# Two key tiles computed together at the start, three warm-up products, and U for tile 8 in another place

## The chip, the cores and the metric

The kernel runs on the 8 cores of one Trainium2 chip. Each core takes one of the 8 sequences of the input on its own; the cores share nothing but the memory system. The metric is the time on the device in microseconds (us), that of the slowest core. Within a core five engines work side by side and wait for each other through semaphores: TensorE (PE: matrix products; PEld is its loading of the stationary operand), VectorE (DVE), ScalarE (ACT), GpSimd (POOL), and SyncE (SP), which here issues most of the transfers. Each engine takes its own instructions strictly in the order in which they are written.

## The reference

For each sequence `x` (2048 tokens x 512), all in fp32:

```python
q = softmax(x @ Wq, axis=-1)
k = softmax(x @ Wk, axis=-2)                    # over the tokens
ctx = k.T @ (x @ Wv) / sqrt(32)
y = (q @ ctx) / 512 @ Wo + bo
x1 = layernorm(x + y)
w = clip(round(kernel / s), -8, 7) * s          # s = max(abs(kernel)) / 7
out = layernorm(x1 + x1 @ w + bias + (x1 @ a) @ b)   # a: 512 x 16, b: 16 x 512
```

## The kernel before

**Tiling.** The 2048 tokens are 16 tiles of 128 (`TILES`), the 512 features 4 chunks of 128 (`CH`). Every fp32 operand of a product is held in two pieces, a rounded high one (`HI`, ScalarE's copy) and the rest (`LO`, VectorE's subtraction). A product of one tile with a 512 x 512 matrix is 12 instructions: for each of 4 chunks high by high, high by low, and low by high, 512 columns each, all added up in one bank of PSUM. `product` writes them (lines 927, 930 and 933 of the trace). `xp` holds the pieces of the transposed input, `wk` those of Wk.

**Stages.** (1) Loads; K(t) = x(t) Wk for the 16 tiles, written to `keys`, with a running maximum in `kmax`; between K(3) and K(7) the four steps VO(m), which multiply Wv by Wo. (2) Q(t) = x(t) Wq and its softmax; G = exp(K)^T x over all tiles; M = G (Wv Wo), normalised. (3) Attention A(t), first layernorm (Y, N1), and the turning of x1 over memory: W1(t) (VectorE turns 32 x 32 blocks, ScalarE issues the store), L1(t) (SyncE loads), T(t) and Tlow(t) (pieces, ScalarE and GpSimd). (4) The feed-forward product F(t): 8 instructions (line 1071) and a ninth (line 1075) that multiplies the low-rank part; then Z(t) (VectorE), its statistics, N2(t) and the store of the output.

**The low-rank part.** U(t), for even t, makes x1 a for the tiles t and t+1 (8 instructions, line 1053, TensorE). Uhigh(t) (ScalarE, line 600) and Ulow(t) (VectorE, line 689, `wq<-bank,wq 16x256`) take it out of PSUM into pieces, and line 1075 of F(t) waits for Ulow(t).

**What sets the order.** One function, `walk`, calls the steps of the whole program in one fixed sequence; each engine runs through it and takes the steps that it has a part in. So moving a call in `walk` moves it on every engine that takes part in the step. SyncE's `setup` issues the loads in one queue: tile 0 of the transposed input (256 KB), the four chunks of Wk (256 KB each), tile 1 (256 KB), tiles 2 and 3 in one transfer (512 KB), two of the four parts of Wv and Wo (512 KB each), tiles 4 to 7 (1 MB), the other two parts, Wq (1 MB), and the rest. X(t) makes the two pieces of input tile t, WK(c) those of chunk c of Wk. `warm` multiplies `kmax`, which is zero then, `WARM` times: products of 384 columns in plain fp32, each recorded as two instructions (line 943). K(0) waits for each chunk of Wk in turn, high piece and low piece; K(1) needs all four chunks and tile 1.

In steps A to F of the third stage a table `FED` says which F(t) runs with which A(s); the last turn of that loop is s = 16 (`TILES`), after which only F(7) to F(15) are left.

## Time and profile before

| | |
|---|---|
| time, median of 3 runs (lowest to highest) | 257.42 us (257.26 to 257.47) |
| the profiled execution: its time | 256.55 us |
| the profiled execution: span of its slowest core (core 2) | 254.0 us |
| spans of the 8 cores | 252.3 to 254.0 us |
| busy, core 2: TensorE, VectorE, ScalarE, GpSimd | 245.7, 178.6, 122.8, 83.9 us |

The profile page is of the slowest core, the trace has all eight. The profiled execution took 256.55 us, of which 254.0 lie between the first and the last instruction; 2.55 us lie around them. A row of a timeline gives start, duration, engine, line, operation, output and inputs, shape, count, and in brackets how long the engine had been idle before and what ended that. The ends of products are modelled by the profiler, so successive products overlap in it; what counts is the distance from start to start.

### The profile page before, as it was taken

What the parts mean: (1) busy time and instruction counts of PE and PEld (TensorE: products, weight loads), DVE (VectorE), ACT (ScalarE), POOL (GpSimd) and SP (SyncE); (2) the same over time, 40 slices, a digit from 0 to 9 for tenths busy, and PEclk for the clock granted to TensorE, in tenths of its full rate; (3) what the DMA queues carried; (4) which work ended last, traced back from release to release, by engine and by line L of the source; (5) the groups of instructions that cost most, each with busy time, mean ns of one, the idle gap of its engine ahead of it and who ended that gap; (6) DMA issues with size and microseconds to landing.
All of it is one profiled execution on the core that took longest, in us unless ns stands there. A gap on an engine that the chain in (4) does not pass through costs nothing.

```text
span 253.3 us, 3462 instructions; the slowest of 8 cores (252.3 to 254.0 us)
## 1 busy us (share of the span) xinstructions
PE 245.9 (97%) x1105; PEld 201.2 (79%) x1105; DVE 178.6 (71%) x337; ACT 123.0 (49%) x219; POOL 83.6 (33%) x149
## 2 busy tenths in 40 slices
PE   7999999999999999999999999999999999999991
PEld 4587888888888888888888888888888888887881
DVE  3554568696567597777765557767978787798884
ACT  4543555633574567766554322445334454446641
POOL 1000223000052242343320001135457675767852
PEclk9999999999999999999999999999999999999999
DMA  7999999431004214323220202567546566455533
GB/s 173 278 336 298 293 247 338 139 94 67 0 0 132 66 51 128 82 85 84 65 55 8 80 2 78 153 184 185 171 118 193 158 159 188 138 170 152 200 124 126
DMA packets 32418, 35.48 MB, mean 140 GB/s; under 512 B 3376, under 2 KB 19888, under 8 KB 32400
## 3 DMA queue, kind: packets, MB, share of 16 engines
q1 hardware_dynamic: 27792, 26.88, 38.0%
q10 hardware_dynamic: 4608, 8.39, 8.6%
q8 instruction: 8, 0.13, 0.3%
q14 instruction: 10, 0.08, 0.2%
HBM read 22.68 MB, written 12.58 MB: 139 GB/s over the span
## 4 chain that ended last, share of the span: by engine, by line
PE 75%; DVE 7%; POOL 6%; ACT 4%; issue 4%; DMA 2%; ACTq 1%; SPq 0%; POOLq 0%; DVEq 0%
PE bank L930 16%; PE bank L933 15%; PE bank L927 15%; PE bank L1001 6%; PE bank L1000 6%; PE bank L999 6%; PE bank L1071 4%; POOL xp L512 3%; DMA keys<-in_Wk 2%; DVE moments L855 2%; DVE x_turned L786 2%; POOL stats L519 2%; ACT rows L669 2%; PE bank L949 2%; PE bank L950 1%
## 5 line engine op out<-in xcount | busy, mean ns | idle before, releaser
L502 POOL TENSOR_TENSOR keys<-keys,kmax 128x512 f32<-128x512 f32 x16 | 20.8, 1297 | 60.7 <-DVE xnp L689 24.2
L1071 PE MATMUL bank<-wk,xp 128*128 128x512 f32 (+1 forms) x136 | 32.1, 378 | 0.0
L1071 PEld LDWEIGHTS bank<-wk,xp 128*128 128x128 f32 x136 | 24.4, 188 | 4.6
L669 ACT ACTIVATE rows<-rows,stats 128x512 f32<-128x512 f32 x16 | 13.1, 817 | 29.7 <-POOL stats L524 28.4
L927 PE MATMUL bank<-wk,xp 128*128 128x512 f32 x64 | 25.9, 405 | 0.0
L930 PE MATMUL bank<-wk,xp 128*128 128x512 f32 x64 | 25.2, 395 | 0.2 <-DVE wk L689 0.2
L927 PE MATMUL bank<-wq,xp 128*128 128x512 f32 x64 | 25.1, 392 | 0.0
L933 PE MATMUL bank<-wk,xp 128*128 128x512 f32 x64 | 25.1, 392 | 0.0
L930 PE MATMUL bank<-attn,xp 128*128 128x512 f32 x64 | 25.0, 390 | 0.0
L933 PE MATMUL bank<-attn,xp 128*128 128x512 f32 x64 | 25.0, 390 | 0.0
L927 PE MATMUL bank<-attn,xp 128*128 128x512 f32 x64 | 24.9, 390 | 0.0
L930 PE MATMUL bank<-wq,xp 128*128 128x512 f32 x64 | 24.9, 389 | 0.0
L933 PE MATMUL bank<-wq,xp 128*128 128x512 f32 x64 | 24.9, 389 | 0.0
L618 ACT ACTIVATE exp_q<-bank,q_negmax 128x512 f32<-128x512 f32 x16 | 11.0, 685 | 25.2 <-DVE q_negmax L782 22.5
L512 POOL TENSOR_TENSOR xp<-keys,xp 128x512 fp32r<-128x512 f32 x16 | 20.7, 1293 | 6.8 <-ACT xp L664 6.8
L517 POOL TENSOR_TENSOR stats<-stats,eps 128x1 f32<-128x1 f32 x31 | 5.9, 190 | 51.1 <-DVE stats L859 50.9
L581 ACT ACTIVATE keys<-bank 128x512 f32<-128x512 f32 x16 | 9.6, 599 | 26.9 <-PE bank L933 26.9
L855 DVE BATCH_NORM_STATS2 moments<-rows 128x6 f32<-128x512 f32 x31 | 21.5, 695 | 1.1
L718 DVE TENSOR_TENSOR kmax<-kmax,keys 128x512 f32<-128x512 f32 x15 | 10.4, 691 | 16.4 <-ACT keys L581 16.4
L519 POOL TENSOR_TENSOR stats<-stats,half_neg 128x1 f32<-128x1 f32 x31 | 17.1, 551 | 2.4
L999 PE MATMUL bank<-ekp,xnp 128*128 128x512 f32 x44 | 17.1, 389 | 0.0
L1000 PE MATMUL bank<-ekp,xnp 128*128 128x512 f32 x44 | 17.1, 389 | 0.0
(128 smaller groups left out, 557.6 us busy)
## 6 DMA issues: line engine op xcount, KB each, us to landing
rows<-in_x SPq DMA_DIRECT2D x16, 256.0 KB, 6.7
turned<-ffn ACTq DMA_DIRECT2D x16, 256.0 KB, 2.2
ffn<-turned SPq DMA_DIRECT2D x64, 64.0 KB, 2.4
turned<-x_turned ACTq DMA_DIRECT2D x16, 256.0 KB, 3.4
keys<-turned SPq DMA_DIRECT2D x64, 64.0 KB, 2.6
out_dram<-rows SPq DMA_DIRECT2D x16, 256.0 KB, 2.6
rows<-in_xT SPq DMA_DIRECT2D x3, 1024.0 KB, 18.3
keys<-in_WvTo SPq DMA_DIRECT2D x4, 512.0 KB, 11.9
```

What stands on the lines that cost most here:

```text
L502: tt(keys[:, j, :], keys[:, j, :], kshift[:, :], ALU.subtract).then_inc(S["k_shifted"], 1)
L512: tt(by_chunk(xp[:, t, LO, :]), by_token(x1_raw[:, t % X1_RAW, :]), by_chunk(xp[:, t, HI, :]).bitcast(fp32), ALU.subtract).then_inc(S["x1T ...
L519: tt(stats[:, t, 2:3], stats[:, t, 1:2], half_neg[:, :], ALU.pow).then_inc(rstd, 1)
L669: nc.scalar.activation(rows[:, t, :], rows[:, t, :], identity, bias=stats1[:, t, 3:4], scale=stats1[:, t, 2:3]).then_inc(S["x1_ready"], 1)
L855: V.bn_stats(place, v).then_inc(seen, 1)
L927: mm(bank, left(HI, c), right(HI, c), start=c == 0, stop=False)
L930: mm(bank, left(HI, c), right(LO, c), start=False, stop=False)
L933: last = mm(bank, left(LO, c), right(HI, c), start=False, stop=c == CH - 1)
L999: mm(SUMS[c][:, :], high, ekp[k][:, HI, :], start=j == 0, stop=False)
L1000: mm(SUMS[c][:, :], high, ekp[k][:, LO, :], start=False, stop=False)
L1001: last = mm(SUMS[c][:, :], low, ekp[k][:, HI, :], start=False, stop=end)
L1071: mm(bank[:, part], xp[:, t, piece, chunk(c)], ffn[:, HI, c, part], start=c == 0 and piece == HI, stop=False)
```

## The change

`TOGETHER = 2`: tiles 0 and 1 are multiplied by Wk together, chunk by chunk, in a new step KK, and K(0) and K(1) issue nothing on TensorE any more (their other engines' parts stay). The load of tile 1 and its X(1) move from behind the four chunks of Wk to behind the first. After the first chunk of tile 0, and after the first chunk of tile 1, KK issues a product of zeros of 256 columns (`filler`). K(2) writes to another bank (`key_bank`), so that it need not wait for K(0) to be stored. `WARM` is 3 in place of 4. X(2) and X(3) come one step earlier, and VO_pieces(0) comes before K(2)'s store in place of K(3)'s. In the turn s = 16, U(8) and Uhigh(8) stand ahead of N1(15) and Z(6), and Ulow(8) ahead of W1(15).

```diff
@@ -47,7 +47,9 @@
 WV, WO = 0, 1
 
 HALVES = slice(0, D // 2), slice(D // 2, D)
-WARM = 4
+
+TOGETHER = 2
+WARM = 3
 
 
 FED = (None,) * 7 + (0, 1, 2, None, 3, 4, None, 5, 6)
@@ -86,14 +88,21 @@
     step("X", 0)
     for c in range(CH):
         step("WK", c)
+        if c + 1 < TOGETHER:
+            step("X", c + 1)
+    step("KK")
 
     for t in range(TILES):
-        if t < FOLD_AT or t == FOLD_AT + FOLDED:
+        if t + TOGETHER <= FOLD_AT:
+            step("X", t + TOGETHER)
+        if t == FOLD_AT + FOLDED:
             step("X", t + 1)
         if t >= FOLD_AT + FOLDED and t + 2 < TILES:
             step("X", t + 2)
         folds = FOLD_AT <= t < FOLD_AT + FOLDED
-        if folds:
+        if t == FOLD_AT - 1:
+            step("VO_pieces", FOLDS_FROM)
+        if folds and t > FOLD_AT:
             step("VO_pieces", FOLDS_FROM + t - FOLD_AT)
         step("K", t)
         if folds:
@@ -194,6 +203,9 @@
         f = FED[s] if s < TILES else None
         before = FED[s - 1] if s > 0 else None
         low_rank = f is not None and f % 2 == 0
+        if s == TILES:
+            step("U", before + 2)
+            step("Uhigh", before + 2)
         if s > 0:
             step("N1", s - 1)
         if s <= LATE:
@@ -208,14 +220,12 @@
         if low_rank:
             step("Ulow", f)
         if s == TILES:
-            step("U", before + 2)
-            step("Uhigh", before + 2)
             step("T", LATE_TURNED_AT[before + 1])
+            step("Ulow", before + 2)
         if s > 0 and not short(s - 1):
             step("W1", s - 1)
             step("L1", s - 1)
         if s == TILES:
-            step("Ulow", before + 2)
             step("Tlow", LATE_TURNED_AT[before + 1])
             step("N2", before)
             break
@@ -363,6 +373,10 @@
         SUMS, PROJ, TURN = banks[0:4], banks[4:6], banks[6:8]
         ATTN, FEED, LOW_RANK = TURN + SUMS[0:2], SUMS[3:4] + PROJ, SUMS[2]
 
+        def key_bank(t):
+
+            return TURN[1] if t == 2 else PROJ[t % 2]
+
         LAST = FEED[(TILES - 1) % 3], ATTN[(TILES - 1) % 4]
 
         names = """xt_high xt_low k_psum k_stored k_max q_psum q_max q_exp q_recip_ready pT_high pT_low pT_low_pool
@@ -411,7 +425,8 @@
                 xt(0)
                 for c in range(CH):
                     sp.dma_start(wk32[:, c, :], Wk[chunk(c), :]).then_inc(wk_loaded[c], 16)
-                xt(1)
+                    if c + 1 < TOGETHER:
+                        xt(c + 1)
                 xt(2)
                 vo(0)
                 vo(1)
@@ -578,7 +593,7 @@
 
                     act.wait_ge(S["wq_high"], CH)
                     act.wait_ge(S["wq_low"], CH)
-                nc.scalar.activation(keys[:, t, :], PROJ[t % 2][:, :], copy).then_inc(S["k_stored"], 1)
+                nc.scalar.activation(keys[:, t, :], key_bank(t)[:, :], copy).then_inc(S["k_stored"], 1)
 
             def VO_split(c):
                 act.wait_ge(S["vo_psum"], CH)
@@ -951,24 +966,55 @@
                     last = mm(SUMS[c][:, :], low, vop[:, m, WO, HI, :], start=False, stop=m == CH - 1)
                 last.then_inc(S["vo_psum"], 1)
 
+            def KK():
+
+                def part(t, c, left, right):
+                    return mm(key_bank(t)[:, :], xp[:, t, left, chunk(c)], wk[:, right, c, :],
+                              start=c == 0 and left == right, stop=c == CH - 1 and right == LO)
+
+                def filler():
+
+                    mm(TURN[0][:, 0:2 * P], kmax[:, 0:P], kmax[:, 0:2 * P], start=True, stop=True)
+
+                for c in range(CH):
+
+                    ahead = range(min(c + 1, TOGETHER))
+                    pe.wait_ge(S["xt_high"], len(ahead))
+                    pe.wait_ge(S["wk_high"], c + 1)
+                    for t in ahead:
+                        part(t, c, HI, HI)
+                        pe.wait_ge(S["xt_low"], t + 1)
+                        part(t, c, LO, HI)
+                    pe.wait_ge(S["wk_low"], c + 1)
+                    for t in ahead:
+                        last = part(t, c, HI, LO)
+                        if c == CH - 1:
+                            last.then_inc(S["k_psum"], 1)
+                    if c + 1 < TOGETHER:
+                        filler()
+                        t = c + 1
+                        pe.wait_ge(S["xt_high"], t + 1)
+                        for done in range(c + 1):
+                            part(t, done, HI, HI)
+                            part(t, done, HI, LO)
+                        pe.wait_ge(S["xt_low"], t + 1)
+                        for done in range(c + 1):
+                            part(t, done, LO, HI)
+                        filler()
+
             def K(t):
-                def high_there(c):
-                    if t == 0:
-                        pe.wait_ge(S["wk_high"], c + 1)
-
-                def low_there(c):
-                    if t == 0:
-                        pe.wait_ge(S["wk_low"], c + 1)
+                if t < TOGETHER:
+                    return
 
                 def x_low_there(c):
                     if c == 0:
                         pe.wait_ge(S["xt_low"], t + 1)
 
                 pe.wait_ge(S["xt_high"], t + 1)
-                if t >= 2:
+                if t > 2:
                     pe.wait_ge(S["k_stored"], t - 1)
-                product(PROJ[t % 2][:, :], from_xp(t), lambda piece, c: wk[:, piece, c, :], high_there,
-                        low_there, x_low_there).then_inc(S["k_psum"], 1)
+                product(key_bank(t)[:, :], from_xp(t), lambda piece, c: wk[:, piece, c, :], None,
+                        None, x_low_there).then_inc(S["k_psum"], 1)
 
             def KT():
                 pe.wait_ge(S["k_max"], TILES)
@@ -1083,7 +1129,7 @@
                 for bank, half in zip(LAST, HALVES):
                     feed(bank, half)
 
-            walk({"warm": warm, "VO": VO, "K": K, "U": U, "KT": KT, "KB": KB, "Q": Q, "G": G, "KS": KS, "M": M, "A": A, "F": F})
+            walk({"warm": warm, "VO": VO, "KK": KK, "K": K, "U": U, "KT": KT, "KB": KB, "Q": Q, "G": G, "KS": KS, "M": M, "A": A, "F": F})
 
 
 def kernel(L0_attn_x, L0_attn_Wq, L0_attn_Wk, L0_attn_Wv, L0_attn_Wo, L0_attn_bo, L0_ffn_kernel, L0_ffn_bias,
```

TensorE at its start, before. Bank 4 is K(0), bank 5 K(1); a row is one instruction.

```order
L943 MATMUL bank6<-kmax 128x384 x3
L927 MATMUL bank4<-wk,xp 128x512 [waits wk_high,xt_high]
L930 MATMUL bank4<-wk,xp 128x512 [waits wk_low]
L933 MATMUL bank4<-wk,xp 128x512 [waits xt_low]
L927 MATMUL bank4<-wk,xp 128x512 [waits wk_high]
L930 MATMUL bank4<-wk,xp 128x512 [waits wk_low]
L933 MATMUL bank4<-wk,xp 128x512
L927 MATMUL bank4<-wk,xp 128x512 [waits wk_high]
L930 MATMUL bank4<-wk,xp 128x512 [waits wk_low]
L933 MATMUL bank4<-wk,xp 128x512
L927 MATMUL bank4<-wk,xp 128x512 [waits wk_high]
L930 MATMUL bank4<-wk,xp 128x512 [waits wk_low]
```

After (`L977` is the product of zeros, `L972` a part of KK):

```order
L958 MATMUL bank6<-kmax 128x384 x2
L972 MATMUL bank4<-wk,xp 128x512 [waits wk_high,xt_high]
L972 MATMUL bank4<-wk,xp 128x512 [waits xt_low]
L972 MATMUL bank4<-wk,xp 128x512 [waits wk_low]
L977 MATMUL bank6<-kmax 128x256
L972 MATMUL bank5<-wk,xp 128x512 [waits xt_high]
L972 MATMUL bank5<-wk,xp 128x512
L972 MATMUL bank5<-wk,xp 128x512 [waits xt_low]
L977 MATMUL bank6<-kmax 128x256
L972 MATMUL bank4<-wk,xp 128x512 [waits wk_high,xt_high]
L972 MATMUL bank4<-wk,xp 128x512 [waits xt_low]
L972 MATMUL bank5<-wk,xp 128x512
```

Of the 24 products of the two tiles, the first three of tile 1 moved ahead of the second chunk of Wk, and the others are spread over the chunks; after the last chunk there are 6 where there were 3 and 12.

ScalarE at its start, before, and then after. `xp<-rows` is X(t), `wk<-keys` WK(c), `keys<-bank` the store of K(t), and the first `xp<-keys` VO_pieces(0).

```order
L567 ACTIVATE xp<-rows 128x512 [waits xt_loaded0]
L560 ACTIVATE wk<-keys 128x512 [waits wk_loaded0]
L560 ACTIVATE wk<-keys 128x512 [waits wk_loaded1]
L560 ACTIVATE wk<-keys 128x512 [waits wk_loaded2]
L560 ACTIVATE wk<-keys 128x512 [waits wk_loaded3]
L567 ACTIVATE xp<-rows 128x512 [waits xt_loaded1]
L581 ACTIVATE keys<-bank4 128x512 [waits wk_low,k_psum]
L567 ACTIVATE xp<-rows 128x512 [waits xt_loaded2]
L581 ACTIVATE keys<-bank5 128x512 [waits wk_low,k_psum]
L567 ACTIVATE xp<-rows 128x512 [waits xt_loaded2]
```

```order
L582 ACTIVATE xp<-rows 128x512 [waits xt_loaded0]
L575 ACTIVATE wk<-keys 128x512 [waits wk_loaded0]
L582 ACTIVATE xp<-rows 128x512 [waits xt_loaded1]
L575 ACTIVATE wk<-keys 128x512 [waits wk_loaded1]
L575 ACTIVATE wk<-keys 128x512 [waits wk_loaded2]
L575 ACTIVATE wk<-keys 128x512 [waits wk_loaded3]
L582 ACTIVATE xp<-rows 128x512 [waits xt_loaded2]
L596 ACTIVATE keys<-bank4 128x512 [waits wk_low,k_psum]
L582 ACTIVATE xp<-rows 128x512 [waits xt_loaded2]
L596 ACTIVATE keys<-bank5 128x512 [waits wk_low,k_psum]
L571 ACTIVATE xp<-keys 128x512 [waits vo_loaded0]
L571 ACTIVATE xp<-keys 128x512
```

X(1) moved ahead of the last three chunks of Wk, X(2) and X(3) each one place up, and VO_pieces(0) ahead of the store of K(2).

ScalarE in the turn s = 16, before, and then after. `rows<-rows,stats1` is N1(15), `wq<-bank2,one_rows` Uhigh(8), `rows<-rows,stats2` N2.

```order
L676 ACTIVATE rows<-rows,stats2 128x512 [waits z_shift]
L669 ACTIVATE rows<-rows,stats1 128x512 [waits y_shift]
L600 ACTIVATE wq<-bank2,one_rows 96x256 [waits f_psum,ones_set,u_psum]
L664 ACTIVATE xp<-keys 128x512 [waits x1_loaded3]
L631 DMA turned<-x1_turned3 128x512 [waits x1_blocks]
```

```order
L691 ACTIVATE rows<-rows,stats2 128x512 [waits z_shift]
L615 ACTIVATE wq<-bank2,one_rows 96x256 [waits f_psum,ones_set,u_psum]
L684 ACTIVATE rows<-rows,stats1 128x512 [waits y_shift]
L679 ACTIVATE xp<-keys 128x512 [waits x1_loaded3]
L646 DMA turned<-x1_turned3 128x512 [waits x1_blocks]
```

VectorE in the same turn, before, and then after: `x1_turned3` is W1(15), `wq<-bank2,wq` Ulow(8), `stats2` the end of Zmean(6) and `bank4` Z(7).

```order
L863 TENSOR_SCALAR stats2<-stats2 128x1 [waits z_mean]
L786 STREAM_TRANSPOSE x1_turned3<-rows 128x4x4x32 [waits x1_stored3,x1_ready]
L689 TENSOR_TENSOR wq<-bank2,wq 16x256 [waits u_high]
L876 SCALAR_TENSOR_TENSOR rows<-bank4,w_scale,rows 128x512 [waits f_psum]
```

```order
L878 TENSOR_SCALAR stats2<-stats2 128x1 [waits z_mean]
L704 TENSOR_TENSOR wq<-bank2,wq 16x256 [waits u_high]
L801 STREAM_TRANSPOSE x1_turned3<-rows 128x4x4x32 [waits x1_stored3,x1_ready]
L891 SCALAR_TENSOR_TENSOR rows<-bank4,w_scale,rows 128x512 [waits f_psum]
```

Uhigh(8) and N1(15) changed places, and so did Ulow(8) and W1(15). TensorE's own order is the same there.

## Rows read from the trace of the kernel before

**Rows 1.** the cores view: span and mean granted TensorE clock of a core
```profile
core 0: 252.3 us, clock 0.997
core 1: 253.7 us, clock 0.996
core 2: 254.0 us, clock 0.997
...
core 6: 253.9 us, clock 0.999
```

**Rows 2.** timeline of TensorE, core 2: start us, us, engine line op out<-in count [idle before <-releaser]
```profile
1.44 5.42 PE L943 MATMUL bank<-kmax 128*128 128x384 f32 x8 [1.44 <-DVE kmax L692]
6.16 0.94 PE L927 MATMUL bank<-wk,xp 128*128 128x512 f32 x1
...
13.68 0.39 PE L933 MATMUL bank<-wk,xp 128*128 128x512 f32 x1
13.91 0.39 PE L927 MATMUL bank<-wk,xp 128*128 128x512 f32 x1
...
30.46 0.39 PE L949 MATMUL bank<-xp 128*128 128x512 f32 x1
```

**Rows 3.** timeline of ScalarE, core 2, the first 15 us
```profile
6.26 0.63 ACT L560 ACTIVATE wk<-keys 128x512 fp32r<-128x512 f32 x1 [0.99 <-DMA keys<-in_Wk]
7.89 0.63 ACT L560 ACTIVATE wk<-keys 128x512 fp32r<-128x512 f32 x1 [1.00 <-DMA keys<-in_Wk]
...
10.08 0.63 ACT L567 ACTIVATE xp<-rows 128x512 fp32r<-128x512 f32 x1 [0.47 <-DMA rows<-in_xT]
...
14.11 0.60 ACT L581 ACTIVATE keys<-bank 128x512 f32<-128x512 f32 x1 [1.83 <-PE bank L933]
```

**Rows 4.** timeline of VectorE, core 2, lower pieces
```profile
6.92 0.69 DVE L689 TENSOR_TENSOR wk<-keys,wk 128x512 fp32r<-128x512 f32 x1 [0.92 <-ACT wk L560]
...
27.41 2.04 DVE L689 TENSOR_TENSOR xp<-keys,xp 128x512 fp32r<-128x512 f32 x2 [0.27 <-ACT xp L556]
```

**Rows 5.** timeline of ScalarE, core 6, the first 15 us
```profile
7.46 0.63 ACT L560 ACTIVATE wk<-keys 128x512 fp32r<-128x512 f32 x1 [2.30 <-DMA keys<-in_Wk]
...
12.58 0.63 ACT L567 ACTIVATE xp<-rows 128x512 fp32r<-128x512 f32 x1 [0.60 <-DMA rows<-in_xT]
14.39 0.60 ACT L581 ACTIVATE keys<-bank 128x512 f32<-128x512 f32 x1 [1.18 <-PE bank L933]
```

**Rows 6.** timeline of ScalarE, core 1, the first 15 us
```profile
7.38 1.30 ACT L560 ACTIVATE wk<-keys 128x512 fp32r<-128x512 f32 x2 [2.61 <-DMA keys<-in_Wk]
...
13.94 0.60 ACT L581 ACTIVATE keys<-bank 128x512 f32<-128x512 f32 x1 [1.57 <-PE bank L933]
```

**Rows 7.** timeline of ScalarE, core 0, the first 21 us
```profile
12.99 0.60 ACT L581 ACTIVATE keys<-bank 128x512 f32<-128x512 f32 x1 [0.58 <-PE bank L933]
...
19.50 0.63 ACT L567 ACTIVATE xp<-rows 128x512 fp32r<-128x512 f32 x1 [0.39 <-DMA rows<-in_xT]
```

**Rows 8.** timeline of TensorE, core 2, F(7), F(8) and the start of F(9)
```profile
225.70 2.01 PE L1071 MATMUL bank<-wk,xp 128*128 128x512 f32 x8
...
227.78 1.99 PE L1071 MATMUL bank<-wk,xp 128*128 128x512 f32 x8
230.13 0.50 PE L1075 MATMUL bank<-b_pieces,wq 96*128 96x512 f32 x1 [0.36 <-DVE wq L689]
230.47 1.99 PE L1071 MATMUL bank<-wk,xp 128*128 128x512 f32 x8
```

**Rows 9.** timeline of ScalarE, core 2, N1(15)
```profile
228.06 0.82 ACT L669 ACTIVATE rows<-rows,stats 128x512 f32<-128x512 f32 x1 [1.81 <-POOL stats L524]
```

**Rows 10.** timeline of VectorE, core 2, W1(15) and Ulow(8)
```profile
228.91 0.71 DVE L786 STREAM_TRANSPOSE x_turned<-rows 128x512 f32<-128x512 f32 x1 [0.70 <-ACT rows L669]
229.66 0.42 DVE L689 TENSOR_TENSOR wq<-bank,wq 16x256 fp32r<-16x256 f32 x1
```

**Rows 11.** timeline of TensorE, core 1, first product of chunk 1
```profile
8.07 0.50 PE L927 MATMUL bank<-wk,xp 128*128 128x512 f32 x1 [0.83 <-ACT wk L560]
```

## The prediction

> **What bounds the kernel now.** I read the cores view first [rows 1]: the granted clock is near 1 on all cores, and the spans differ by 1.7 us, from 252.3 to 254.0. Then the timelines of the start. The store of K(1) on ScalarE starts 0.20 us after the first product of K(2) (14.11 and 13.91 on core 2, [rows 2, 3]; [rows 5 to 7] have that store on three more). So K(2) begins at 12.99 - 0.20 = 12.79 on core 0, at 13.74 on core 1, 13.91 on core 2 and 14.19 on core 6. The span less that start is 239.5, 240.0, 240.1 and 239.7 us. The early start of core 0 is thus its short span, nearly one to one. From K(2) on the timeline of TensorE shows products at a step of 0.23 us (13.68 to 13.91, [rows 2]), and the one idle bracket of more than 0.1 us is the one in F(8) [rows 8]. What TensorE gains before 13.91 or in F(8) is therefore gained at the end, unless something else becomes late; what the other engines gain is nothing by itself.
>
> **Part 1, the start.** Before, K(0) needs all chunks of Wk, and only then come the 12 products of K(1). The transfers land one after the other; on core 2 ScalarE takes what lands third at 6.26, fourth at 7.89 and sixth at 10.08, each at once [rows 3]. I take the slots as given: all six are 256 KB, and only their contents change places. Tile 1 is now third, chunk 1 of Wk fourth, chunk 3 sixth. A high piece takes 0.63 us (rows 3), a low one 0.69 [rows 4], and the next engine starts 0.03 us after it (6.26 + 0.63 = 6.89, VectorE at 6.92); I allow 0.06. Chunks are counted from 0, as in the code.
>
> Core 2, after: tile 1 has its high piece at 6.89 and its low one at 6.89 + 0.06 + 0.69 = 7.64. The last of the three early products of tile 1 starts at 7.70 and takes 0.33 (a product that waited holds up the next by 0.34 in place of 0.23: 230.13 to 230.47, [rows 8]). Then the second product of zeros: at the low clock one half of 384 columns took 5.42 / 8 = 0.68 us [rows 2], so 256 columns cost 2 x 0.68 x 256 / 384 = 0.90, and 0.45 at the high clock, to 8.48. Chunk 1 is there at 7.89 + 0.63 + 0.06 = 8.58. So both products of zeros are hidden on this core. From there 18 products, 18 x 0.23 + 0.10 = 4.24, if nothing waits: K(2) at 12.8, against 13.91, a gain of 1.1. Nothing does wait: chunk 3's low piece is there at 10.08 + 0.63 + 0.06 + 0.69 + 0.06 = 11.5, and the first product that needs it is the last but one, at 12.3.
>
> The fourth warm-up product that is taken away is worth nothing in itself: its 2 x 0.68 = 1.4 us lie before the second slot that matters (tile 1 at 7.64), and the first filler stands in the same gap. Nor does the new bank cost anything: K(3) still waits for the store of K(1), more than a product's length ahead.
>
> The other cores decide, as the slowest one counts. Core 6: the third slot lands at 7.46 [rows 5], low piece at 8.84, last early product at 8.90, then 0.33 + 0.45 + 18 x 0.23 = 4.92: K(2) at 13.8 against 14.19, a gain of 0.4. Here the second product of zeros is not hidden and costs up to its 0.45. Its tiles 2 and 3 are taken at 12.58, the latest of all: high piece 13.2, low piece 14.0, for the third product of K(2) at 14.3, so just ahead. Core 1: third slot 7.38 and chunk 1 right behind it [rows 6], K(2) at 13.7 against 13.74, a gain of nothing. Core 0 is ahead of the others by a us and decides nothing. So part 1 is worth 1.1 on core 2, 0.4 on core 6 and 0 on core 1.
>
> What follows moves up by 0 to 1.1 us and could be late. Tiles 4 to 7 land at 19.50 on core 0 [rows 7] where the engine already waited 0.39: high piece 20.1, low piece 20.9. K(4) comes 36 products, 8.2 us, behind K(2), on core 0 at about 12.5 + 8.2 = 20.7, and needs the low piece at its third product, 21.1: covered, with 0.2 to spare. VO(2) starts at 30.46 [rows 2] and its pieces end at 27.41 + 2.04 = 29.45 [rows 4]: 1.0 us of cover, and these pieces move up with the store of K(4), unless Wq lands late, where ScalarE stands still. If that cover goes, it costs 0.1 to 0.4 us. VO_pieces(0) ahead of K(2)'s store delays that store, for which nobody waits soon.
>
> **Part 2, U for tile 8.** F(7) takes 227.78 - 225.70 = 2.08 us, F(8) takes 230.47 - 227.78 = 2.69 [rows 8]: 0.61 more, since its ninth product waits for Ulow(8). That one started at 229.66, behind W1(15) at 228.91 [rows 10], and Uhigh(8) stood behind N1(15), before which ScalarE had been idle for 1.81 us [rows 9]. U(8) itself is written, and done, ahead of F(7), which starts at 225.70. So Uhigh(8) fits into the idle time, from 226.25 on, and delays nothing, and Ulow(8) runs when VectorE is free, at 228.91 - 0.70 = 228.2, to 228.65. W1(15) still starts at 228.91. The ninth product is due at 227.78 + 1.85 = 229.6: it waits for nothing. Gain 0.6 us, on every core, and what follows (Z(7) behind Ulow on VectorE) moves up as well. The bounds are 0 (GpSimd, which makes the shifts and the low pieces for the last tiles, is late next) and 0.6.
>
> **The sum.** Slowest core before: 254.0. After: core 1 253.7 - 0 - 0.6 = 253.1; core 6 253.9 - 0.4 - 0.6 = 252.9; core 2 254.0 - 1.1 - 0.6 = 252.3. So 0.9 by these landings. They are drawn anew in each execution, on either side of the comparison; the other cores gain about 0.9 in part 1, so a draw without a core 1 would give 1.2 to 1.5. I take 1.0. The profiled execution's 256.55 becomes 255.5, and the median of the runs, 0.87 above it, 257.42 - 1.0 = 256.4.
>
> **A rule against the change.** The first real product of core 2 took 0.94 us and a later one 0.39 [rows 2]: the clock rose from its low level (1.2 GHz) to its high one (2.4 GHz) there, after 5 us of products without a gap. The change takes one warm-up product away and puts short waits between the first real ones, with the zeros in them. The Trainium skill, TensorE: Matmul & The Clock Gate, Part 1, "HAM oscillation", says that waits between bursts of products can bring the low clock back. By that rule the start would be rival 3 below; by core 1 it would not: there the first product after the longest gap of the start, 0.83 us, took 0.50, the 0.1 of any product that waited included [rows 11].
>
> **Rivals.**
> 1. The whole gain: in most executions no core has a late third slot. All gain 1.1 + 0.6: 255.7. For it: six of eight cores have taken the third slot by 7.0. Against: with eight draws one is mostly late.
> 2. The start gives nothing: the slowest core is always one whose third slot is late, and the unhidden zeros (0.45) or a late Wq, VO(2), takes the rest. Only part 2 is left: 256.8. For it: core 1 now. It goes to 257.0 or more if these cost 0.2 more than the order gives.
> 3. Slower: the clock rises late, or falls again in the gaps of KK. Each product at the low clock costs 0.43 in place of 0.23. If the 18 products after chunk 1 run so, that is 3.6 us more; less the 1.6 of both gains on an average core, 257.42 + 3.6 - 1.6 = 259.4. It decides from about 8 such products. Against: the gaps are filled with zeros, and what is left of them is shorter than core 1's gap of 0.83.
> 4. Part 2 does not do what it says: the wait at F(8) goes, but a later F waits for GpSimd's pieces of tile 13 or 15. Only the start is left, 0.4 to 0.5: 256.9 to 257.0.
>
> **Chances.** Forecast 0.55, rival 1 0.15, rival 2 0.17, rival 3 0.06, rival 4 0.07. A measurement of this kernel tells about 0.2%, 0.5 us, from no change. Faster by more, below 256.9: the forecast but for 0.03, rival 1, half of rival 2 and nearly half of rival 4: 0.78. Within 0.2%: 0.15. Slower: rival 3 and what I overlook, 0.07. The range runs from 255.5 (rival 1 with its waits at VO gone too) to 257.2 (rival 2 with a late Wq); it leaves out rival 3 and some 0.08 at its ends.
>
> **What would show it.** Part 1: the first product of K(2) at 12.5 to 13.8 on the eight cores (before 12.8 to 14.2), 18 products of KK at 0.23 us with no wait after chunk 1, the first product of chunk 1 right behind a product of zeros where the third slot landed after 7.2. Part 2: no idle time ahead of line 1075's successor in F(8), F(8) 2.08 us long, Ulow ahead of the turning of tile 15. Wrong would be: products of KK at 0.43 us after 8 us, a third slot that lands later than before, or a new idle bracket on TensorE behind K(4), VO(2) or F(9).

## The result and the profile after

The changed kernel takes 255.85 us (median of 8 runs, 255.58 at the lowest) where the kernel before takes 257.14 us beside it (8 runs). The ratio is 0.9953 with an interval of 0.9931 to 0.9976: about 1.2 us faster, 0.6 to 1.8 by the interval. The forecast was 256.4 us. Disturbed runs, like the one at 290.84 us here, are left out of every ratio and every mean over cores, though not out of the medians in us, where they lift one (the 257.79 us of the second run of the first part alone) by 1.7 us. The profiled execution took 255.58 us (before 256.55).

The cores view of the changed kernel, its slowest and its fastest core: span and mean granted clock.

```profile
core 0: 253.4 us, clock 0.995
...
core 5: 252.0 us, clock 0.996
```

The slowest span went from 254.0 to 253.4, the fastest from 252.3 to 252.0 [rows 1]. The slowest core is now core 0, which was the fastest before, so no core is slow by nature. Core 0 has the latest start of K(2), for which the landings of the first loads decide; what lies behind the start of the last product adds 5.5 to 6.2 us, another amount on each core.

**The start.** Timeline of TensorE, core 0 of the changed kernel, columns as in [rows 2]. L958 is the warm-up, L972 the products of K(0) and K(1), L977 the products of zeros, L942 the first product of K(2).

```profile
1.44 3.99 PE L958 MATMUL bank<-kmax 128*128 128x384 f32 x6 [1.44 <-DVE kmax L707]
5.15 1.13 PE L972 MATMUL bank<-wk,xp 128*128 128x512 f32 x3
6.12 0.59 PE L977 MATMUL bank<-kmax 128*128 128x256 f32 x2
7.50 1.22 PE L972 MATMUL bank<-wk,xp 128*128 128x512 f32 x3 [0.79 <-ACT xp L582]
8.56 0.59 PE L977 MATMUL bank<-kmax 128*128 128x256 f32 x2
9.95 4.36 PE L972 MATMUL bank<-wk,xp 128*128 128x512 f32 x18 [0.79 <-ACT wk L575]
14.15 0.39 PE L942 MATMUL bank<-wk,xp 128*128 128x512 f32 x1
```

Timeline of ScalarE, same core: the high piece of tile 1 (L582), then those of chunk 1, and of chunks 2 and 3 (L575).

```profile
6.82 0.63 ACT L582 ACTIVATE xp<-rows 128x512 fp32r<-128x512 f32 x1 [1.82 <-DMA rows<-in_xT]
9.18 0.63 ACT L575 ACTIVATE wk<-keys 128x512 fp32r<-128x512 f32 x1 [1.73 <-DMA keys<-in_Wk]
9.98 1.15 ACT L575 ACTIVATE wk<-keys 128x512 fp32r<-128x512 f32 x2 [0.17 <-DMA keys<-in_Wk]
```

The order of work is the one forecast. ScalarE has made the high piece of chunk 1 at 9.81, and the 18 products behind chunk 1 run without a gap in 4.20 us (9.95 to 14.15; the forecast had 4.24 with what waited). What is off is when they may start. Chunk 1, fourth to land, is taken at 9.18 here, 2.36 us behind tile 1, and K(2) starts at 14.15. On core 2 before, it was 1.63 us between the third and the fourth [rows 3]. Over the eight cores K(2) now starts at 14.15, 14.01, 13.15, 12.90, 13.28, 13.10, 13.27 and 13.59; the forecast had 12.5 to 13.8. Two costs show on some of these cores: one that the forecast named, and one that it took for covered. On core 1 the high piece of chunk 1 is done at 9.36, but its product starts at 9.73, behind the second product of zeros, which starts at 9.48: about 0.24 us are lost to zeros. On cores 2, 3 and 7 products of K(2) wait for the pieces of tiles 2 and 3, and the first product of VO(0) comes 0.34 to 0.41 us later behind K(2) than on the others.

One thing is better than forecast. TensorE on core 2 before, the end of K(3) (L933) and the start of VO(0):

```profile
19.12 0.39 PE L933 MATMUL bank<-wk,xp 128*128 128x512 f32 x1
19.41 0.50 PE L949 MATMUL bank<-xp 128*128 128x512 f32 x1
19.75 0.40 PE L950 MATMUL bank<-xp 128*128 128x512 f32 x1
```

VO(0) waited there for its low pieces, which VectorE ended at 19.35: steps of 0.29 and 0.34 us in place of 0.23. With VO_pieces(0) one place earlier both steps are 0.23 us on all eight cores, so each core gains 0.17 us.

**U for tile 8.** TensorE, core 0, F(8) and the start of F(9), which answer to [rows 8]; then Uhigh(8) (L615) and N1(15) (L684) on ScalarE, and Ulow(8) (L704) and W1(15) (L801) on VectorE, which answer to [rows 9, 10].

```profile
227.74 1.99 PE L1117 MATMUL bank<-wk,xp 128*128 128x512 f32 x8
229.57 0.40 PE L1121 MATMUL bank<-b_pieces,wq 96*128 96x512 f32 x1
229.80 2.00 PE L1117 MATMUL bank<-wk,xp 128*128 128x512 f32 x8
```

```profile
226.16 0.46 ACT L615 ACTIVATE wq<-bank,one_rows 96x256 fp32r<-96x256 f32 x1
228.06 0.82 ACT L684 ACTIVATE rows<-rows,stats 128x512 f32<-128x512 f32 x1 [1.45 <-POOL stats L539]
```

```profile
228.22 0.42 DVE L704 TENSOR_TENSOR wq<-bank,wq 16x256 fp32r<-16x256 f32 x1
228.91 0.71 DVE L801 STREAM_TRANSPOSE x_turned<-rows 128x512 f32<-128x512 f32 x1 [0.28 <-ACT rows L684]
```

F(8) takes 2.06 us, was 2.69, and has no idle bracket left. Uhigh(8) lies in what was idle time of ScalarE, Ulow(8) ahead of W1(15).

**A new wait.** On six of the eight cores the time from the start of the first product of VO(0) to that of the last fell from 228.30 to 227.56 us. On core 3 it rose to 228.62, on core 6 it is 227.99. TensorE on core 3, in F(12), then ScalarE there:

```profile
237.12 2.02 PE L1117 MATMUL bank<-wk,xp 128*128 128x512 f32 x8
239.90 0.50 PE L1121 MATMUL bank<-b_pieces,wq 96*128 96x512 f32 x1 [0.76 <-DVE wq L704]
```

```profile
238.40 0.63 ACT L679 ACTIVATE xp<-keys 128x512 fp32r<-128x512 f32 x1 [1.05 <-DMA keys<-turned]
238.94 0.45 ACT L615 ACTIVATE wq<-bank,one_rows 96x256 fp32r<-96x256 f32 x1
```

L679 is T(15). It waits for its load, and Uhigh(12), L615, is queued behind it on ScalarE; Ulow(12) and the ninth product of F(12) wait for that. The same pattern as in F(8) before, with a load in place of GpSimd.

### The profile page after: what moved, and what is told of

The parts are those of the page before. It is cut to its first block, busy times and chain, and to the rows that moved or that the text cites. A ratio compares the mean times of both kernels' runs of the same rounds, so it can differ in the third digit from the quotient of the medians.

```text
span 253.4 us, 3468 instructions; the slowest of 8 cores (252.0 to 253.4 us)
## 1 busy us (share of the span) xinstructions
PE 244.4 (96%) x1107; PEld 201.1 (79%) x1107; DVE 178.5 (70%) x337; ACT 122.7 (48%) x219; POOL 83.8 (33%) x149
## 4 chain that ended last, share of the span: by engine, by line
PE 93%; DMA 3%; DVE 1%; POOL 0%; SPq 0%; issue 0%; ACT 0%; POOLq 0%
PE bank L942 18%; PE bank L948 18%; PE bank L945 18%; PE bank L1117 11%; PE bank L1047 6%; PE bank L1046 6%; PE bank L1045 6%; PE bank L1099 3%; DMA keys<-in_Wk 3%; PE bank L972 2%; PE bank L966 1%; PE bank L965 1%; PE bank L964 1%; PE bank L1121 1%; PE bank L934 0%
## 5 line engine op out<-in xcount | busy, mean ns | idle before, releaser
L684 ACT ACTIVATE rows<-rows,stats 128x512 f32<-128x512 f32 x16 | 13.1, 817 | 29.6 <-POOL stats L539 28.3
L942 PE MATMUL bank<-wq,xp 128*128 128x512 f32 x64 | 25.1, 392 | 0.0
L942 PE MATMUL bank<-attn,xp 128*128 128x512 f32 x64 | 24.9, 390 | 0.0
L942 PE MATMUL bank<-wk,xp 128*128 128x512 f32 x56 | 21.8, 389 | 0.0
L945 PE MATMUL bank<-wk,xp 128*128 128x512 f32 x56 | 21.8, 389 | 0.0
L948 PE MATMUL bank<-wk,xp 128*128 128x512 f32 x56 | 21.8, 389 | 0.0
```

Of the source, the lines that this page charges most:

```text
L684: nc.scalar.activation(rows[:, t, :], rows[:, t, :], identity, bias=stats1[:, t, 3:4], scale=stats1[:, t, 2:3]).then_inc(S["x1_ready"], 1)
L942: mm(bank, left(HI, c), right(HI, c), start=c == 0, stop=False)
L945: mm(bank, left(HI, c), right(LO, c), start=False, stop=False)
L948: last = mm(bank, left(LO, c), right(HI, c), start=False, stop=c == CH - 1)
```

## The experiments

The kernels ran in three groups: U alone, start alone, no zeros and the change again in the first; four warm-ups, Uhigh(12) moved, zeros doubled and the old start in the second; the last four in the third. The change as it stands was run again in the first group alone, so in the second and the third a kernel is set beside it only by what each takes off the kernel before of its own group. The kernel before took 256.25, 257.23 and 256.46 us in them, so only kernels of one group are set side by side in us. Below, "mean core" and "slowest core" are means over the executions of a kernel of the mean and of the largest span of its cores. In the kernel before they are 253.32 and 253.99, 253.86 and 254.68, 253.26 and 253.94.

**The second part alone.** The start is that of before, only U(8) is moved:

```diff
+        if s == TILES:
+            step("U", before + 2)
+            step("Uhigh", before + 2)
...
-            step("U", before + 2)
-            step("Uhigh", before + 2)
...
+            step("Ulow", before + 2)
...
-            step("Ulow", before + 2)
```

> The kernel before with the move of U(8), Uhigh(8) and Ulow(8) alone; the start is the old one. Both theories: F(8) takes 2.07 us in place of 2.69, no idle time in it, on all cores, and the time falls by 0.6 us, ratio 0.9977 (0.45 to 0.7 us). They part on what is left for the start. Theory A (the prediction): the start is worth some 0.5 us on the slowest core, so this kernel stays 0.5 us above the whole change. Theory B (from the trace after): the slowest core's start is no earlier than before, since the chunk of Wk that lands fourth is late on some core, so this kernel is within 0.2 us of the whole change. Its eight cores also give eight more draws of the old start: K(2) at 12.8 to 14.2 on average 13.7.

Measured: 255.13 us, ratio 0.9955 (0.9941 to 0.9969). Mean core 252.69, slowest 253.27, so 0.63 and 0.72 us less than before. Core 0 of it, TensorE in F(8):

```profile
227.14 1.99 PE L1072 MATMUL bank<-wk,xp 128*128 128x512 f32 x8
228.97 0.40 PE L1076 MATMUL bank<-b_pieces,wq 96*128 96x512 f32 x1
229.20 2.00 PE L1072 MATMUL bank<-wk,xp 128*128 128x512 f32 x8
```

The second part alone has the time of the whole change within its interval. Its eight cores start K(2) at 13.09 to 14.20, at 13.56 on average. The gap in F(8) is worth what [rows 8] gave.

**The first part alone.** All of the new start, with U(8) where it was before:

```diff
-WARM = 4
+TOGETHER = 2
+WARM = 3
...
+        if c + 1 < TOGETHER:
+            step("X", c + 1)
+    step("KK")
```

> The whole change without the move of U(8): new start, old place of U. Theory A: 0.4 to 0.7 us faster than before, ratio 0.998. Theory B: within 0.2 us of before, ratio 0.9995 to 1.000. Both: F(8) idle 0.3 us and 2.69 us long. The start of K(2) over the eight cores: A 12.5 to 13.8, mean 13.0; B mean 13.4 and the latest above 13.9.

Measured: 256.25 us, ratio 0.9997 (0.9978 to 1.0017). Mean core 252.78, which is 0.54 less than before; slowest core 253.95, which is 0.04 less. The mean core gets 0.54 us, where the forecast had 0.4 to 0.5 for the slowest and 0.9 for most others; the slowest gets nothing. The ninth product of F(8) is 0.46 to 0.56 us late on all cores. K(2) starts at 12.68 to 15.56, without core 5 at 13.39 on average, as theory B has it. The slowest core of the profiled execution, core 5, shows one reason; TensorE:

```profile
8.56 1.52 PE L971 MATMUL bank<-wk,xp 128*128 128x512 f32 x3 [1.54 <-ACT xp L581]
9.88 1.06 PE L976 MATMUL bank<-kmax 128*128 128x256 f32 x2
10.37 5.35 PE L971 MATMUL bank<-wk,xp 128*128 128x512 f32 x18
15.56 0.39 PE L941 MATMUL bank<-wk,xp 128*128 128x512 f32 x1
```

Tile 1 was late (landed at 7.86). TensorE was idle for 1.54 us, and behind that the 18 products took 5.19 us (10.37 to 15.56) and not 4.2, and the zeros 1.06 and not 0.59. The windows view of this core has the granted clock as the third figure from the end of a row:

```profile
9.00:10.00 1.00, 1.00 (x4) 0.63 (x3) 0.91 (x2) 0.82 (x3) 0.00 (x0) 0.50 1.15 297
10.00:11.00 1.00, 1.00 (x4) 0.82 (x3) 1.00 (x2) 0.62 (x1) 0.00 (x0) 0.50 0.90 338
11.00:12.00 1.00, 1.00 (x3) 0.73 (x3) 0.35 (x1) 0.00 (x0) 0.00 (x0) 0.50 1.01 348
```

It is at its low level, half of 2.4 GHz, behind the idle bracket, and it is back at 1.00 from 13 us on; the 18 products lose 0.9 us by it. The products of zeros stand before this gap and behind it, but their 0.59 us don't fill it.

**No zeros.** The change without its two products of zeros; they add nothing to any result:

```diff
                     if c + 1 < TOGETHER:
-                        filler()
...
                         for done in range(c + 1):
                             part(t, done, LO, HI)
-                        filler()
```

> The whole change without the two products of zeros in KK; warm-up as in the change. Theory A: the zeros cost up to 0.45 us where the third and fourth slots land close together, and hold no clock: 0 to 0.3 us faster than the change, 18 products of KK in 4.2 us, each step 0.23. Rival C: the zeros keep the clock up; without them products of KK or of K(2) run at a step of 0.43 on some core, 1 to 4 us slower than the change.

Measured: 255.67 us, ratio 0.9973 (0.9948 to 0.9999). Mean core 252.27, as good as with the zeros (252.24, next experiment), but the slowest 253.68. Of its 88 core spans 12 come with a mean granted clock below 0.9895, and these are 1.69 us above the median core on average; the kernel before has none among 200, the change as it stands one among 64. The 76 others are at 252.03 us on average, the 63 others of the change at 252.20: on a core that keeps its clock the zeros cost some 0.2 us. An estimate from the traces agrees: on the 64 profiled cores with zeros the second product of zeros holds up the first product of chunk 1 by about 0.15 us on average, mostly by 0.24 where it does so. The eight profiled cores start K(2) at 12.60 to 13.15; their chunk 1 also happened to land early, at 7.78 on average. In the profiled execution no core lost its clock, though TensorE was idle for 1.19 us on core 3:

```profile
5.47 1.84 PE L972 MATMUL bank<-wk,xp 128*128 128x512 f32 x6
8.50 4.36 PE L972 MATMUL bank<-wk,xp 128*128 128x512 f32 x18 [1.19 <-ACT wk L575]
12.75 0.50 PE L942 MATMUL bank<-wk,xp 128*128 128x512 f32 x1
```

So the zeros give up about 0.2 us on the cores that would keep the clock anyway, and make the fall of the clock rare; in the mean core the two cancel, in the slowest core the zeros are ahead by 0.46 us (the two ratios have overlapping intervals). That the low mean clock of these 12 cores sits in the start is inferred from three cores of the kernels with zeros, where a trace shows it; no trace of this kernel caught one.

**The change again,** in the same group, with nothing edited.

> The changed kernel once more, on the same chip as the other three, as the scale for them: ratio 0.995 (0.993 to 0.998), F(8) 2.07 us. Eight more draws of the new start. Theory A: the mean of K(2) is 13.0 and the 13.43 of the first profile was a late draw; theory B: it is again 13.3 to 13.5.

Measured: 254.99 us, ratio 0.9954 (0.9935 to 0.9972). Mean core 252.24, that is 1.08 less than before, slowest 253.22, 0.77 less. Against U alone the mean core gained another 0.45 us, the slowest 0.05. K(2) starts at 13.02 to 14.04 on seven cores, at 13.30 on average, again later than the 13.0 of theory A. Its core 1, 255.1 us at a clock of 0.988, TensorE:

```profile
9.15 1.38 PE L972 MATMUL bank<-wk,xp 128*128 128x512 f32 x3 [1.81 <-ACT xp L582]
10.82 5.73 PE L972 MATMUL bank<-wk,xp 128*128 128x512 f32 x18
16.39 0.39 PE L942 MATMUL bank<-wk,xp 128*128 128x512 f32 x1
```

Again a late tile 1, an idle bracket of 1.81 us, then 18 products in 5.57 us. This one core made the execution 2 us slower than its neighbours (the fastest run of the kernel took 254.61 us).

**Four warm-up products.**

```diff
-WARM = 3
+WARM = 4
```

> The whole change with four warm-up products in place of three. What the runs so far show: with the new start some cores (1 or 2 of 24 in the profiles) idle 1.5 to 1.8 us before the first products of tile 1 and then run part of KK at half clock, K(2) at 15.6 and 16.4 in place of 13.3. Theory D (the clock falls in that gap): a fourth warm-up product lies before the gap and shortens it by at most what is left of its 1.3 us at low clock (the first real products start at 6.6 in place of 5.4, so the gap shrinks by 0.6 to 1.2): fewer late cores, mean of the slowest core's span 0.2 to 0.5 us lower than the change (253.2 to 253.7 in its executions), median core up by 0 to 0.1. Theory A (three are enough, gaps harmless): within 0.1 us of the change in both.

Measured: 255.9 us, ratio 0.9949 (0.9929 to 0.9968); mean core 252.73, slowest 253.71 (1.13 and 0.97 less than before). None of 64 core spans has a clock below 0.9895. The fourth warm-up product is neither needed nor a burden in the mean core, as forecast. Theory D wanted the slowest core 0.2 to 0.5 us lower than the change; it is 0.2 lower by what each takes off its kernel before, and one low clock among 64 spans against none is no evidence either way, so whether a longer warm-up guards the clock stays open. On four of the eight profiled cores the ninth product of F(12) is late, by 0.16 to 0.72 us.

**Uhigh(12) ahead of T(15).** The change, with the order of the wait found above turned round:

```diff
-            if t == first + 2:
+            if t in (first + 2, first + 4):
                 step("Uhigh", t + 1)
...
-        if t % 2 == 1 and first + 2 < t < TILES - 1:
+        if t % 2 == 1 and first + 4 < t < TILES - 1:
             step("Uhigh", t + 1)
```

> The whole change, and Uhigh(12) ahead of T(15) on ScalarE. In the profile after, on 2 of 8 cores Uhigh(12) stood behind T(15), which waited for its load (238.4 on core 3), and F(12)'s ninth product came 0.9 and 0.3 us late. Theory E (that wait is the new one of part 2): no idle time in F(12) on any core; mean core span 0.1 to 0.2 us lower than the change, the slowest core by 0.1 to 0.4; T(15) itself may stay late, its pieces are needed only at U(14), 242.1. Rival: U(14) then waits in its place, on the same cores, and nothing is gained.

Measured: 255.56 us, ratio 0.9939 (0.9914 to 0.9963), mean core 252.51, slowest 253.47 (1.35 and 1.21 less than before). TensorE, then ScalarE, of its core 0:

```profile
237.35 2.01 PE L1117 MATMUL bank<-wk,xp 128*128 128x512 f32 x8
239.20 0.40 PE L1121 MATMUL bank<-b_pieces,wq 96*128 96x512 f32 x1
```

```profile
237.55 0.47 ACT L615 ACTIVATE wq<-bank,one_rows 96x256 fp32r<-96x256 f32 x1
238.79 0.63 ACT L679 ACTIVATE xp<-keys 128x512 fp32r<-128x512 f32 x1 [0.76 <-DMA keys<-turned]
```

Uhigh(12) now stands ahead of T(15). T(15) waits 0.76 us for its load here, and 0.62 on core 1, but F(12) doesn't: no core waits in it, and the time from VO(0) to the last product is 227.56 to 227.91 us on all eight. Over all profiled cores F(12)'s ninth product is late on 14 of the 56 with U(8) moved and Uhigh(12) not, on none of the 32 with U(8) in its old place, and on none of the 24 with both moves. Uhigh(12)'s place behind T(15)'s load was the cause. U(14) doesn't wait in its place, so the rival fails.

**Zeros doubled** (a second product of zeros behind the first one, ahead of the products of tile 1):

```diff
                     if c + 1 < TOGETHER:
                         filler()
+                        filler()
                         t = c + 1
```

> The whole change with two products of zeros in place of one in the first gap of KK (after the first chunk of tile 0). Theory D: 0.45 to 0.9 us more work in the gap before tile 1, so gaps above 1.4 us become rare and with them the cores that fall to half clock: no core more than 1.5 us above the median core, mean of the slowest core 0.2 to 0.5 us lower than the change. Rival F: the zeros delay the early products of tile 1 on the cores whose third slot is early, median core up by 0.1 to 0.3 us, and the slowest core gains nothing.

Measured: 256.02 us, ratio 0.9954 (0.9936 to 0.9971); mean core 252.80, slowest 253.78. The mean core is 0.07 us above that with four warm-ups, none of 96 core spans has a clock below 0.9895. The longer zeros lie in the wait for tile 1 and cost nothing that these numbers show. One of the eight profiled cores still has an idle bracket of 1.97 us behind them, at an unchanged clock. Whether they guard the clock better than one product is not settled: losses are too rare with one.

**The old start with both moves of U.** Uhigh(12) moved as above, the start that of before.

```diff
-TOGETHER = 2
-WARM = 3
+WARM = 4
...
-    step("KK")
```

> The kernel before with part 2 and Uhigh(12) ahead of T(15); old start. From the first batch: part 2 alone gave a mean core of 252.69 and a mean slowest core of 253.27 against 253.32 and 253.99. Theory B+E: mean core 252.6, slowest 253.1 to 253.2, ratio to before 0.9945 to 0.9965, and the times of single runs within 0.8 us of each other. If the new start is worth its 0.5 us on the slowest core, the kernel e5_uhigh_before_t15 beats this by 0.3 us or more; if it is not, they are equal or this one is ahead.

Measured: 255.84 us, ratio 0.9958 (0.9939 to 0.9976); mean core 253.16, slowest 253.99. Beside the kernel with Uhigh(12) moved and the new start, the new start is worth 0.65 us in the mean core and 0.52 in the slowest here, the largest value for it in any pair; in the median times it is 0.28 us.

**The second part alone, again** (the same edit as in the first).

> Part 2 alone, once more, in one call with f2 and f3, since the chip's level differs from call to call. Mean core 0.6 us below before, slowest core 0.5 to 0.8 below. It is the scale for the start: whole change less this.

Measured: 255.72 us, ratio 0.9967 (0.9953 to 0.9982); mean core 252.70, slowest 253.42 (0.56 and 0.52 less than before).

**The first part alone, again.**

> The new start alone, once more. Theory G (what the first two calls point to): the start makes the mean core 0.5 us faster, but the slowest of eight only 0 to 0.3, since late third slots (8.3 us and more on 1 of 14 cores) and falls of the clock widen the spread: ratio 0.9985 to 1.000, more than 0.8 us above the median core in 8 to 15% of cores, against 5% before. Theory A: 0.5 us on the slowest as well, ratio 0.998. Theory B: nothing at all, ratio 1.000.

Measured: 257.79 us, ratio 0.9997 (0.9972 to 1.0022), the same ratio as in the first group. Mean core 252.81, 0.45 less than before; slowest 254.29, 0.35 more. Of its core spans 8 of 64 are more than 0.8 us above the median core of their execution, of those before 9 of 272: theory G holds. In the profiled execution core 3 took 255.7 us at a clock of 0.987 and the median core 252.7. TensorE, core 3:

```profile
9.36 1.52 PE L971 MATMUL bank<-wk,xp 128*128 128x512 f32 x3 [2.09 <-ACT xp L581]
11.17 5.55 PE L971 MATMUL bank<-wk,xp 128*128 128x512 f32 x18
16.56 0.39 PE L941 MATMUL bank<-wk,xp 128*128 128x512 f32 x1
```

The third case of the same chain: tile 1 landed at 8.66, 2.09 us idle, 18 products in 5.39 us.

**Uhigh(12) ahead of T(15), again.**

> The whole change with Uhigh(12) ahead of T(15), once more, as the best so far (0.9939). Theory G: 0.1 to 0.5 us faster than f1, ratio 0.993 to 0.996; no idle time in F(12). Theory B: equal to f1.

Measured: 255.36 us, ratio 0.9954 (0.9932 to 0.9976); mean core 252.09, slowest 253.18 (1.17 and 0.76 less than before). No core waits in F(12). Three cores lose 0.2 to 0.4 us at VO(2) instead. Core 2: TensorE at the end of the key tile ahead of VO(2) and its start; then ScalarE, a chunk of Wq (L620) and the high pieces for VO(2) (L571); then VectorE, their low pieces.

```profile
29.51 0.39 PE L948 MATMUL bank<-wk,xp 128*128 128x512 f32 x1
30.02 0.50 PE L964 MATMUL bank<-xp 128*128 128x512 f32 x1
```

```profile
26.81 0.63 ACT L620 ACTIVATE wq<-keys 128x512 fp32r<-128x512 f32 x1 [1.20 <-DMA keys<-in_Wq]
27.34 1.14 ACT L571 ACTIVATE xp<-keys 128x512 fp32r<-128x512 f32 x2
```

```profile
27.99 1.97 DVE L704 TENSOR_TENSOR xp<-keys,xp 128x512 fp32r<-128x512 f32 x2 [1.58 <-ACT xp L571]
```

ScalarE stood still for 1.20 us for Wq, the pieces behind it end at 29.96, and TensorE loses 30.02 - 29.51 - 0.23 = 0.28 us. Two of its 80 core spans had a clock below 0.9895, and they were 2.55 us above the median: in the median execution the slowest core is only 0.9 above it, so the two add (2.55 - 0.9) x 2 / 10 = 0.3 us to the mean of the slowest.

**The loads swapped alone.** Tile 1 loads and is split ahead of chunk 1 of Wk, as in the change; the products are in the order of before, K(0) and then K(1), and U(8) is where it was:

```diff
+        if c == 0:
+            step("X", 1)
...
-        if t < FOLD_AT or t == FOLD_AT + FOLDED:
+        if 0 < t < FOLD_AT or t == FOLD_AT + FOLDED:
...
-                xt(1)
+                    if c == 0:
+                        xt(1)
```

> The kernel before with the order of the loads alone: tile 1 and X(1) ahead of chunks 1 to 3 of Wk, K(0) and K(1) one after the other as before, four warm-up products, no zeros in between. Theory H (what lands where depends on the content): the fourth slot lands 0.4 us later than in the old order (8.1 in place of 7.7 on average) and the sixth 0.3 earlier (9.55 in place of 9.85), in this kernel as in the new start, though no step of KK is in it. Rival (chance of the draws): the slots land as in the old order, 7.7 and 9.85. K(2): K(0)'s chunk 3 becomes ready at the sixth slot + 1.4 = 11.0, then 1.5 products and 12 of K(1): 14.1 on average against 13.8, time 0.2 to 0.5 us slower than before. If the clock falls in the longer gap after the first chunk, some cores are another 1 to 2 us late.

Measured: 257.71 us, ratio 1.0048 (1.0028 to 1.0067), slower by about 1.2 us. Mean core 254.08, slowest 255.31 (0.82 and 1.37 more than before). TensorE, core 7, the first product of chunk 1:

```profile
6.53 0.40 PE L936 MATMUL bank<-wk,xp 128*128 128x512 f32 x1
8.99 0.50 PE L930 MATMUL bank<-wk,xp 128*128 128x512 f32 x1 [2.06 <-ACT wk L563]
...
10.29 0.39 PE L930 MATMUL bank<-wk,xp 128*128 128x512 f32 x1
```

Here the clock stayed up over 2.06 us. Theory H holds: the fourth load landed at 8.00 us on average and the sixth at 9.29 (forecast 8.1 and 9.55). Its eight cores start K(2) at 13.91 to 14.55, 0.5 us later on average than before. Of its 72 core spans 8 had a clock below 0.9895, 1.62 us above the median; it has no zeros in the gap, and without zeros it was 12 of 88 with the new start as well. The swap by itself is a loss, in the landing and in the clock. What the change earns at the start it earns by computing something while chunk 1 is on its way.

## Why the prediction was right, and where it was not

**What bounds the kernel.** Right. From the first product of K(2) to that of VO(0) it takes 5.50 to 5.58 us on all 32 profiled cores with the old start, and 5.44 to 5.59 on 59 of the 64 with the new start and its zeros. On the five others products of K(2) wait for tiles 2 and 3, and it takes 5.67 to 5.85; the forecast had these pieces "just ahead". From VO(0) to the last product it takes 228.24 to 228.35 us on the eight cores of the kernel before and 227.49 to 227.81 with U(8) moved wherever neither F(12) nor VO(2) waits. A late start goes through to the end, on the three cores whose clock fell as well.

**The landing slots.** This step failed: "I take the slots as given: all six are 256 KB, and only their contents change places." The table has the time at which the k-th load had landed (ScalarE, when it is free, takes it 0.02 us later), over 32 profiled cores in the old order of loads and 80 in the new:

| slot | old order, mean | new order, mean |
|---|---|---|
| third | 6.58 | 6.82 |
| fourth | 7.59 | 8.11 |
| sixth | 9.80 | 9.50 |

The fourth slot, on which the new start hangs, comes 0.5 us later, the sixth 0.3 earlier, where nobody waits. Single landings scatter by 0.4 to 0.5 us about these two means, and by 0.7 about the third, whose 0.24 is therefore not sure. The latest third slot of the 32 is at 7.72; in the new order five of the 80 are later than that by more than 0.3 us, up to 8.66. So in the profiled change K(2) starts at 12.90 to 14.15 in place of 12.5 to 13.8. Why the landings shift when tile 1 moves up is open: the runs vary nothing but the order, and on core 2 of both kernels all six loads move in packets of 2048 bytes.

**The size of part 1.** The term "0.4 to 0.5" for the slowest core was too large. Five pairs give it in the slowest core: 0.04 and -0.35 (start alone against before), 0.05 (change against U alone), 0.24 (Uhigh(12) moved, against U alone; it holds that move too) and 0.52 (Uhigh(12) moved, new start against old). Their mean is 0.10 us; the last pair has it at its forecast size, the others do not, and the two ratios of the start alone are 0.9997 with 1 well inside. In the mean core the same pairs give 0.54, 0.45, 0.45, 0.61 and 0.65. The forecast had 0.9 for the other cores. In the traces the first product of K(2) comes at 13.70 on average with the old start (32 cores) and at 13.55 with the new one and its zeros (64 cores; 13.42 without the three on which the clock fell). So K(2) itself gains 0.15 us, or 0.3 where the clock holds. The later fourth slot takes 0.5 of the 0.9, and the zeros that are not hidden take more. Another 0.17 comes from VO(0), which no longer waits for its low pieces: a term that the forecast put at nothing. Together that is 0.3 to 0.45, a little under the spans' 0.45 to 0.65, and the scatter of the traced cores allows for the difference. What the forecast also missed is that the new start spreads the cores. Of eight draws the slowest counts, and the standard deviation of a core's span rose from 0.43 us before to 0.60 in the repeated change.

**The clock.** The forecast gave rival 3 a chance of 0.06 as something that hits the whole kernel. It came as something that hits a core now and then: five of the 504 core spans of the kernels with the new start and its zeros in the three groups have a clock below 0.9895, and one of the 56 of the first measurement (two of 664 in the kernel before, none of 232 with the old start and U moved). The six are 2.1 to 3.3 us over the kernel's median core. That count has only the heavier cases: core 5 of the start alone, shown above, is at 0.993. The condition was named, "falls again in the gaps of KK"; the gap of 0.83 on core 1 [rows 11], used against it, was too short to tell, and "what is left of them is shorter" failed: in the profiled change TensorE already stands for 1.32 us on core 1 and 1.16 on core 4 ahead of tile 1. In the kernels with zeros six profiled cores have a bracket of 1.5 us or more there. On three the clock fell behind it (1.54, 1.81 and 2.09 us), on three it did not (1.89, 1.97 and 2.48). TensorE on core 2 of the first run with Uhigh(12) moved:

```profile
9.10 1.23 PE L972 MATMUL bank<-wk,xp 128*128 128x512 f32 x3 [2.48 <-ACT xp L582]
10.17 0.59 PE L977 MATMUL bank<-kmax 128*128 128x256 f32 x2
10.41 4.47 PE L972 MATMUL bank<-wk,xp 128*128 128x512 f32 x18
```

So a long wait for tile 1 goes before each traced fall, but its length does not tell whether the clock falls; what does is open. A fall costs 0.9 to 1.3 us in the 18 products, not the 3.6 of rival 3, as the clock comes back while they run. The Trainium skill, TensorE: Matmul & The Clock Gate, Part 1, "HAM oscillation", says that waits between bursts of products can bring the low clock back. The three brackets with products at half the clock behind them agree; the 2.48 us above show that not each wait does.

**The cover at VO(2).** The forecast put 0.1 to 0.4 us on a late Wq. Three cores of the second run with Uhigh(12) moved and one of the first pay just that. In the profiled change no core does.

**Part 2.** Right in mechanism and in the size on the core: F(8) lost 0.63 us against a forecast of 0.61, mean core 0.63 and 0.56, slowest core 0.72 and 0.52. In time it gave more, 1.1 and 0.7 us by the medians.

**Rival 4** came true in part, and by another cause than it named. A later F does wait, F(12), but for Uhigh(12) behind T(15)'s load and not for GpSimd. It is on two of eight cores of the profiled change, 0.15 and 0.76 us, and it goes when Uhigh(12) is moved. The forecast checked Uhigh(8) and what stands before it, and did not look at the next U's neighbours on ScalarE, whose cover had been the 0.6 us that now were gone.

**The sum.** Forecast -1.0, measured -1.2. The total came out near, but by luck and not by its terms: in the slowest core part 2 gave 0.5 to 0.7 and part 1 about 0.1 in place of 0.4 to 0.5. Part of the rest is between the slowest core's span and the time: it is 2.35 to 2.59 us on average in the kernel before and 2.01 to 2.35 in the edited kernels, 0.02 to 0.54 less than before in the same group. None of the experiments was built for this difference, and its cause stays open. It is smaller with either part alone too (by 0.33 and 0.42 with U alone, by 0.02 and 0.43 with the start alone), so it says nothing about the split. All three signs of being wrong that the forecast named were seen, if not on all cores: products of KK at the low clock, third slots later than before, a new idle bracket behind F(9). By mechanism the case was nearest to rival 2, by time to the forecast.

**The best version** is the change with Uhigh(12) ahead of T(15): 0.9939 and 0.9954 in two groups. Beside the change as it stands its gain is not separated by the intervals, but the gap it removes is absent from all its 16 profiled cores.

## What to carry to other kernels

When a change swaps the order of loads, don't take the landing times as fixed slots: bound each by the latest seen, because the work that hangs on a swapped load moves with it; here the load that was swapped into the fourth place came 0.5 us later than the one it replaced. With several cores, forecast the slowest one from the spread, not from the mean gain; a start that gains half a us on the mean core can give nothing where one core in eight draws a late load. And where a wait is taken out, look at the next operation of the same kind on the same queue: what was covered by the old wait is next in line.

## What the runs showed of the hardware

- **Idle TensorE, then half the clock, in some draws.** Idle brackets of 1.54, 1.81 and 2.09 us ahead of tile 1 were followed by products of zeros of 1.05 and 1.06 us in place of 0.59 and by 18 products in 5.19 to 5.57 us in place of 4.2 to 4.3; the granted clock there is 0.50. Brackets of 1.89, 1.97 and 2.48 us at the same place, and one of 2.06 us in the kernel with the loads swapped, were followed by full speed. So the length of the gap does not decide it alone.
- **Products of zeros make the fall rare, at a small price:** a clock below 0.9895 on 12 of 88 core spans without them and on 5 of 504 with them. The mean core is the same (252.27 and 252.24 us), but the cores that keep their clock are 0.17 us slower with them (252.03 and 252.20).
- **Landing times depend on the order of equal loads:** the fourth of six loads of 256 KB landed at 7.59 us on average in the old order and at 8.11 in the new one, the sixth at 9.80 and 9.50. The swap alone, with no other edit, shows it too (8.00 and 9.29).
